# A fused attention and ternary feed-forward block on eight cores: maxima split after the transpose, exponentials' remainders in four parts, halved waits in the tail, and a new hand-written order

## The chip, the cores and the metric

The kernel runs on the 8 cores of one Trainium2 chip, each with its own share of the batch and no exchange between cores. The time is the device time of the slowest core in microseconds (us). One execution was profiled; its trace is that of the slowest core, core 3.

## The reference

There are 32 sequences of 128 tokens with 256 features. Each goes through a layer norm, a self-attention with 16 heads of 16 features (stage A below), a cross-attention over a context (stage B), a feed-forward of 1024 inner features (stage C), and a gated feed-forward with weights rounded to -1, 0, 1 and activations rounded to 8 bits (stage E):

```python
a = _mha(x, x, x, ..., tgt_mask);                 x = _ln(x + a, ln1_g, ln1_b)
a = _mha(x, encoder_output, encoder_output, ...); x = _ln(x + a, ln2_g, ln2_b)
f = relu(x @ ff_w1 + ff_b1) @ ff_w2 + ff_b2;      return _ln(x + f, ln3_g, ln3_b)
...
gate = silu(_bitlinear(x, w_gate)); up = _bitlinear(x, w_up)
return _bitlinear(gate * up, w_down)
```

`_mha` is softmax(q k / 4 + mask) v, and `_bitlinear` quantises each row of its input by that row's largest magnitude.

## The kernel before

Each core has 4 sequences, taken as two groups (g = 0, 1) of two (b = 0, 1). Nothing is scheduled at run time. A table `ORDER` lists, for each engine, the steps in which it issues its instructions, written as `group:stage.step.b.part`; every engine runs its list strictly in order and waits on semaphores for what it needs. The engines are PE (TensorE), ACT (ScalarE), DVE (VectorE), POOL (GpSimd) and SP (issues DMAs). A table `BANK` says which of three PSUM banks (`lin_A`, `lin_B`, `lin_C`) a step's product goes to, and a step waits until the bank's earlier user has been read. A table `FILL` puts unused matmuls (`occupy`, L678, 512 columns, result overwritten) ahead of named PE steps, after the wait for the bank and before the wait for the data.

The steps that the prediction follows, for one sequence:

- Start: `Ap.norm`/`Ap.N` (norm), `Ap.T` (transpose), `Ap.Q`, `Ap.K`, `Ap.V`; `Bp.K`, `Bp.V` are the context's keys and values, `Bp.T`, `Bp.Q` the queries of stage B. `set.rows` and `set.spread` bring the biases through DRAM into `brows` and `brows_qk`; `set.bv.0`, `set.bv.1` fold value biases into rows. Q and K are split into high and low halves by ACT and DVE and copied by SP (`inQ`, `inK`, L625) into stacks `stk_Q`, `stk_K`, whose unused rows DVE clears first (`set.zero.0` to `set.zero.3`, L1092).
- `smax.b.q`: PE makes the scores of four heads (L802 or L805, then L809) in one of two banks, DVE reduces them to negated maxima `nm` (L1174). Four of them make a sequence.
- `M.b`: the maxima are split into a high and a low bf16 part on DVE (L1182, L1184), PE transposes both (L820), ACT copies the result to `mT` (L1019).
- `scores.b.h`: PE makes 8 heads' scores transposed, minus the maxima (L834, L839, L841). ACT takes the exponential twice, in f32 (`e`, L1012) and f16 (`ehi`, L1014); POOL subtracts them to get the f16 remainder `elo` (L1408). `values.b.h` multiplies both with the values (L857 to L860).
- `O.b`, `W.b`, `N.b`: transpose, projection, residual and norm. The norms' square root is a power on POOL (L1399).
- `C.T`, `C.F.b.j` (two halves of the inner features, one evacuated by ACT, one by DVE), `C.F2.b` (second product), `C.stats`, `C.apply`.
- `E.norm`, `E.quant` (ACT L1030), `E.TQ` (transpose), `E.GU.b.j` (gate and up products of two halves, j = 0, 2 gate through ACT's tanh, 1, 3 up), `E.R`/`E.Q2` (row maximum and second quantisation, ACT L1037 in two halves), `E.DN.b.0`, `.1` (transposes, L915), `E.DN.b.2` (down product, L919) and the output DMA.

Matmuls that matter here are f32 operands of 256 columns (L701), which cost twice the issue time of a bf16 matmul as wide.

## Time and profile before

| | us |
|---|---|
| median of 3 runs (lowest, highest) | 185.87 (185.07, 186.68) |
| the profiled execution | 186.81 |
| its span on core 3, first to last instruction | 185.0 |
| spans of the 8 cores | 179.9 to 185.0 |
| PE busy on core 3 | 156.4 (85% of the span) |
| DVE, ACT, POOL busy | 125.7, 83.3, 61.0 |

The profiled execution is 1.81 us longer than its span, and 0.94 us above the median of the runs. PE's busy share is an average: it is low in the first quarter and in the last 20 us, and close to full between 107 and 165 us.

### The profile page before, as it was taken

What the parts mean: (1) busy time and instruction counts of PE and PEld (TensorE: products, weight loads), DVE (VectorE), ACT (ScalarE), POOL (GpSimd) and SP (SyncE); (2) the same over time, 40 slices, a digit from 0 to 9 for tenths busy, and PEclk for the clock granted to TensorE, in tenths of its full rate; (3) what the DMA queues carried; (4) which work ended last, traced back from release to release, by engine and by line L of the source; (5) the groups of instructions that cost most, each with busy time, mean ns of one, the idle gap of its engine ahead of it and who ended that gap; (6) DMA issues with size and microseconds to landing.
All of it is one profiled execution on the core that took longest, in us unless ns stands there. A gap on an engine that the chain in (4) does not pass through costs nothing.

```text
span 185.0 us, 3700 instructions; the slowest of 8 cores (179.9 to 185.0 us)
## 1 busy us (share of the span) xinstructions
PE 156.4 (85%) x1435; PEld 118.3 (64%) x1435; DVE 125.7 (68%) x322; ACT 83.3 (45%) x117; POOL 61.0 (33%) x63
## 2 busy tenths in 40 slices
...
GB/s 132 186 79 264 127 128 202 57 113 93 76 154 164 367 9 58 250 147 5 0 47 204 94 4 2 4 0 4 0 0 4 0 0 0 34 0 22 6 0 57
DMA packets 8025, 14.29 MB, mean 77 GB/s; under 512 B 1456, under 2 KB 6214, under 8 KB 7369
## 3 DMA queue, kind: packets, MB, share of 16 engines
...
## 4 chain that ended last, share of the span: by engine, by line
PE 60%; issue 13%; DVE 12%; ACT 8%; POOL 5%; POOLq 0%; DVEq 0%; ACTq 0%
PE lin_C L701 12%; PE lin_A L701 7%; PE lin_B L701 7%; PE smax L809 3%; PE st L841 3%; PE st L839 3%; ACT ehi L1014 2%; ACT e L1012 2%; PE smax L805 2%; PE lin_B L909 2%; PE lin_A L678 2%; PE smax L802 1%; PE lin_A L909 1%; PE st L834 1%; POOL brows L1362 1%
## 5 line engine op out<-in xcount | busy, mean ns | idle before, releaser
L1408 POOL TENSOR_TENSOR elo<-e,ehi 128x1024 f16<-128x1024 f32 x16 | 34.1, 2129 | 49.1 <-ACT ehi L1014 48.9
L1399 POOL TENSOR_TENSOR lrs<-lve,neghalf 128x1 f32<-128x1 f32 (+1 forms) x18 | 11.4, 634 | 50.6 <-DVE lve L1144 50.4
L839 PE MATMUL st<-stk_Q,stk_K 128*128 128x128 f16 x128 | 16.9, 219 | 0.5 <-ACT ehi L1014 0.5
L1174 DVE TENSOR_REDUCE nm_A<-smax 128x4 f32<-128x512 f32 x16 | 10.6, 687 | 5.4 <-PE smax L809 5.4
L809 PEld LDWEIGHTS smax<-stk_K,stk_Q 128*128 128x128 f16 x128 | 10.4, 102 | 5.1 <-issue 0.8
L1012 ACT ACTIVATE e<-st,xcol 128x1024 f32<-128x1024 f32 x8 | 8.9, 1114 | 10.0 <-PE st L841 10.0
L839 PEld LDWEIGHTS st<-stk_Q,stk_K 128*128 128x128 f16 x128 | 12.5, 98 | 1.2 <-ACT ehi L1014 0.6
L809 PE MATMUL smax<-stk_K,stk_Q 128*128 128x128 f16 x128 | 13.1, 228 | 0.0
L1174 DVE TENSOR_REDUCE nm_B<-smax 128x4 f32<-128x512 f32 x16 | 10.4, 682 | 3.8 <-PE smax L809 3.7
L1012 ACT ACTIVATE e<-st 128x1024 f32<-128x1024 f32 x8 | 8.2, 1025 | 9.2 <-PE st L841 9.2
L678 PE MATMUL lin_B<-identb 128*128 128x512 bf16 x21 | 6.5, 403 | 5.9 <-POOL brows L1362 5.1
L857 PE MATMUL av<-vhi_all,ehi 128*128 128x17 f16 x128 | 11.1, 171 | 0.0
L860 PE MATMUL av<-vhi_all,elo 128*128 128x17 f16 x128 | 11.1, 170 | 0.0
L857 PEld LDWEIGHTS av<-vhi_all,ehi 128*128 128x128 f16 x128 | 10.3, 96 | 0.5
L860 PEld LDWEIGHTS av<-vhi_all,elo 128*128 128x128 f16 x128 | 10.0, 96 | 0.0
L701 PE MATMUL lin_C<-hT_C,w 128*128 128x128 f32 x64 | 9.3, 288 | 0.0
L701 PE MATMUL lin_B<-hT_C,w 128*128 128x128 f32 x64 | 9.3, 288 | 0.0
L802 PE MATMUL smax<-mask_add,ident_huge 128*128 128x512 bf16 x16 | 6.8, 426 | 2.5 <-DVE nm_A L1174 2.5
L1014 ACT ACTIVATE ehi<-st,xcol 128x1024 f16<-128x1024 f32 x8 | 8.9, 1108 | 0.0
L841 PE MATMUL st<-mT_A,head_row 128*128 128x128 bf16 x64 | 8.9, 219 | 0.0
L701 PEld LDWEIGHTS lin_B<-hT_C,w 128*128 128x128 f32 x64 | 8.4, 192 | 0.2
L701 PEld LDWEIGHTS lin_C<-hT_C,w 128*128 128x128 f32 x64 | 8.4, 192 | 0.2
...
## 6 DMA issues: line engine op xcount, KB each, us to landing
...
```

The lines of the kernel that those rows point to most:

```text
L678: eng.matmul(bank, identb[:, :], identb[:, :].unsqueeze(1).to_broadcast([P, 4, P]), start=True, stop=True)
L701: mm = eng.matmul(dst, lhs(k), rhs(k), start=(start and k == 0), stop=(end and k == n_k - 1))
L809: mm = eng.matmul(bank[:, i * P:(i + 1) * P], stk[g, "Q"][:, h, tok], stk[g, "K"][:, h, tok], start=False, stop=True, skip_group_check=True)
L839: eng.matmul(dst, stk[st_.g, "K"][:, h, tok], stk[st_.g, "Q"][:, h, tok], start=(s == "B"), stop=False, skip_group_check=True)
L841: mm = eng.matmul(dst, head_row[:, h, :], mT[s][:, b, :], start=False, stop=True, skip_group_check=True)
L857: eng.matmul(dst, high_e, vhi[s][st_.g][:, b, h, :], start=True, stop=False, skip_group_check=True)
L860: mm = eng.matmul(dst, low_e, vhi[s][st_.g][:, b, h, :], start=False, stop=True, skip_group_check=True)
L1012: eng.activation(e32[:, (n - 1) % 2, :], st[:, :], ACT.Exp, scale=SCORE, bias=mask)
L1014: eng.activation(ehi[:, (n - 1) % NE, :], st[:, :], ACT.Exp, scale=SCORE, bias=mask).then_inc(st_drained, 1)
L1174: eng.tensor_reduce(nm[s][:, b, 4 * part:4 * part + 4], smax[(turn - 1) % 2][:, :].rearrange("p (h k) -> p h k", h=4), AX_X, ALU.max, nega ...
L1399: eng.tensor_tensor(lrs[n][:, a:b], lve[n][:, a:b], neghalf[:, 0:b - a], ALU.pow).then_inc(ln_rstd[n], 1)
L1408: eng.tensor_tensor(elo[:, (k - 1) % NE, :], e32[:, (k - 1) % 2, :], ehi[:, (k - 1) % NE, :], ALU.subtract).then_inc(elo_ready, 1)
```

## The change

1. Maxima: PE now transposes the f32 maxima themselves (16 rows of result). ACT copies them as the high part into rows 0 to 15 of `mT`, DVE writes the low part into rows 32 to 47. DVE's two splitting instructions go, one takes their place, now behind PE and ACT.
2. `elo` is made by four POOL instructions of 256 columns in place of one of 1024, and `values` waits for each quarter by itself.
3. `C.F2` waits for the second half of its input halfway through, `E.DN.b.2` likewise.
4. `E.quant` and the second half of `E.Q2` go from ACT to DVE; the halves have semaphores of their own.
5. `brows` is cleared as f32 (half as many elements), by POOL behind the first norm's power instead of ahead of the start of the other engines (`N_FIRST` 7 instead of 8).
6. The five lists of `ORDER`, the banks, and `FILL` are new. There are 45 unused matmuls in place of 73.

```diff
 FILL = """
-    0:Ap.T=2 1:Ap.T=4 0:Bp.K=3 1:Ap.Q=1 0:A.M.0=1 0:set.mean.0=2 0:A.values.1.0=1 1:Bp.K=1
-    1:A.smax.1.1=2 1:A.values.0.0=2 1:A.scores.1.0=3 0:set.mean.1=1 1:A.scores.1.1=1 0:B.smax.0.0=5
...
+    0:A.M.0=1 0:A.smax.1.1=1 1:A.smax.0.3=1 0:A.W.0=1 1:A.M.0=2 0:set.mean.0=1 1:A.scores.0.0=1
...
+    1:E.GU.0.2=2 1:E.GU.0.3=4 1:E.TQ.1=4 1:E.GU.1.0=4 0:E.DN.1.2=4 1:E.DN.0.0=2 1:E.DN.1.2=1
...
-                eng.wait_ge(max_ready[s], G * st_.g + b + 1)
-                eng.transpose(bank[:, :].bitcast(BF16)[:, 0:P], nm2[s][:, b, :], identb[:, :]).then_inc(fill, 1)
+                eng.wait_ge(smax_drained, count("smax", st_.g, (s, "smax", b, 3)))
+                eng.transpose(bank[0:NH, 0:P], nm[s][:, b, :], ident[:, :]).then_inc(fill, 1)
...
-                eng.wait_ge(elo_ready, n)
                 for i in range(8):
+                    if i % (8 // EPARTS) == 0:
+                        eng.wait_ge(elo_ready, (n - 1) * EPARTS + i // (8 // EPARTS) + 1)
...
-                    for j2 in range(2):
-                        eng.wait_ge(*st_.read(("C", "F", k, j2)))
+                    eng.wait_ge(*st_.read(("C", "F", k, 0)))
...
+                    eng.wait_ge(*st_.read(("C", "F", k, 1)))
...
-                    eng.wait_ge(*st_.read(("E", "DN", k, 1)))
+                    eng.wait_ge(*st_.read(("E", "DN", k, 0)))
                     for f in range(FC):
+                        if f == FC // 2:
+                            eng.wait_ge(*st_.read(("E", "DN", k, 1)))
...
-                    eng.activation(mT[s][:, b, :], bank[:, :].bitcast(BF16)[:, 0:P], ACT.Copy).then_inc(drain, 1)
+                    eng.activation(mT[s][0:NH, b, :], bank[0:NH, 0:P], ACT.Copy).then_inc(max_hi[s], 1)
...
-                if name == "quant":
-
-                    eng.wait_ge(ln_out[4], G * g + k + 1)
-                    eng.activation(q1m[:, k, :], h4[:, k, :], ACT.Identity, scale=c1[:, k:k + 1],
-                                   bias=magic_col[:, 0:1]).then_inc(q_ready, 1)
...
-                    eng.tensor_copy(nm2[s][:, b, 0:NH], nm[s][:, b, :]).then_inc(max_hi[s], 1)
...
-                    eng.tensor_tensor(nm2[s][:, b, NH:2 * NH], nm[s][:, b, :], nm2[s][:, b, 0:NH],
-                                      ALU.subtract).then_inc(max_ready[s], 1)
+                    eng.tensor_tensor(mT[s][LO:MROWS, b, :], bank[0:NH, 0:P], mT[s][0:NH, b, :],
+                                      ALU.subtract).then_inc(drain, 1)
...
+                    eng.tensor_scalar(q1m[:, k, :], h4[:, k, :], c1[:, k:k + 1], MAGIC, ALU.mult, ALU.add).then_inc(q_ready, 1)
...
+                    eng.tensor_scalar(q2m[:, 512:1024], z2[:, 512:1024], s2[:, 0:1], MAGIC, ALU.mult, ALU.add).then_inc(q2_ready[1], 1)
...
-            const(eng.memset(brows[:, :], 0.0))
...
+                    const(eng.memset(brows[:, :].bitcast(F32), 0.0))
...
-                    eng.tensor_tensor(elo[:, (k - 1) % NE, :], e32[:, (k - 1) % 2, :], ehi[:, (k - 1) % NE, :],
-                                      ALU.subtract).then_inc(elo_ready, 1)
+                    for q in range(EPARTS):
+                        at = slice(q * 1024 // EPARTS, (q + 1) * 1024 // EPARTS)
+                        eng.tensor_tensor(elo[:, (k - 1) % NE, at], e32[:, (k - 1) % 2, at], ehi[:, (k - 1) % NE, at],
+                                          ALU.subtract).then_inc(elo_ready, 1)
```

Three places of the new order. First DVE, from the copies of the context's keys to the first maxima; `stk_K0` is the clearing of the key stack of group 0, `smax0` and `smax1` are the two score banks. Before:

```order
L1092 MEMSET stk_K0 64x2048
L1160 SCALAR_TENSOR_TENSOR qk_BK<-lin_A,qk_BK 128x512
L1152 SCALAR_TENSOR_TENSOR vlo_B0<-lin_C,vhi_all 128x512
L1092 MEMSET stk_Q1 64x2048
L1092 MEMSET stk_K1 64x2048
L1174 TENSOR_REDUCE nm_A<-smax0 128x4
L1160 SCALAR_TENSOR_TENSOR qk_AQ<-lin_C,qk_AQ 128x512
L1174 TENSOR_REDUCE nm_A<-smax1 128x4
L1174 TENSOR_REDUCE nm_A<-smax0 128x4
L1174 TENSOR_REDUCE nm_A<-smax1 128x4
L1182 CAST nm2_A<-nm_A 128x16
```

Now, around the same maxima:

```order
L1159 SCALAR_TENSOR_TENSOR qk_AQ<-lin_C,qk_AQ 128x512
L1173 TENSOR_REDUCE nm_A<-smax0 128x4
L1173 TENSOR_REDUCE nm_A<-smax1 128x4
L1173 TENSOR_REDUCE nm_A<-smax0 128x4
L1173 TENSOR_REDUCE nm_A<-smax1 128x4
L1173 TENSOR_REDUCE nm_A<-smax0 128x4
L1178 TENSOR_TENSOR mT_A<-lin_B,mT_A 16x128
L1159 SCALAR_TENSOR_TENSOR qk_AK<-lin_A,qk_AK 128x512
L1099 COPY w_BK<-late 128x256
L1173 TENSOR_REDUCE nm_A<-smax1 128x4
L1091 MEMSET stk_K1 64x2048
```

Two clearings (`stk_K0`, `stk_Q1`) now stand earlier, the one of `stk_K1` has gone behind the sixth reduction, and the context's keys and values (`qk_BK`, `vlo_B0`) behind the first sequence's maxima.

Second PE, the products ahead of the first maxima; `w_BVO,cx0` is `Bp.V`, `cx0,w_BK` is `Bp.K`. Before:

```order
L690 MATMUL lin_C<-w_AVO,res_A 128x256 x2
L701 MATMUL lin_A<-w_AVO,hT_A 128x256 x4
L701 MATMUL lin_C<-w_BVO,cx0 128x256 x4
L678 MATMUL lin_B<-identb 128x512 x4
L744 MATMUL lin_B<-ident,h01 128x128 x4
L678 MATMUL lin_A<-identb 128x512 x3
L701 MATMUL lin_A<-cx0,w_BK 128x256 x2
L709 MATMUL lin_A<-level,brows_qk 128x256
L701 MATMUL lin_A<-cx0,w_BK 128x256 x2
```

Now:

```order
L708 MATMUL lin_C<-level,brows_qk 128x256
L700 MATMUL lin_B<-w_AVO,hT_A 128x256 x4
L700 MATMUL lin_A<-hT_A,w_AK 128x256 x2
L708 MATMUL lin_A<-level,brows_qk 128x256
L700 MATMUL lin_A<-hT_A,w_AK 128x256 x2
L708 MATMUL lin_A<-level,brows_qk 128x256
L743 MATMUL lin_C<-ident,h01 128x128 x4
L700 MATMUL lin_C<-hT_A,w_AQ 128x256 x2
```

`Bp.V`, `Bp.K` and the unused matmuls are gone from this stretch (`Bp.K` and `Bp.V` come after the first scores), and the first group's V now stands ahead of its K.

Third PE, the last steps of the tail; `wgT,q1T` and `wuT,q1T` are the gate and up products, `ident,late` with four matmuls the transposes of `E.DN`. Before, from the transpose of the last sequence's quantised rows on:

```order
L749 MATMUL lin_C<-ident,late 128x128 x2
L909 MATMUL lin_B<-wgT,q1T 128x512 x2
L678 MATMUL lin_C<-identb 128x512
L909 MATMUL lin_C<-wuT,q1T 128x512 x2
L678 MATMUL lin_A<-identb 128x512 x2
L909 MATMUL lin_A<-wgT,q1T 128x512 x2
L915 MATMUL lin_B<-ident,late 128x128 x4
L909 MATMUL lin_A<-wuT,q1T 128x512 x2
L678 MATMUL lin_C<-identb 128x512 x2
L915 MATMUL lin_C<-ident,late 128x128 x4
```

Now:

```order
L677 MATMUL lin_A<-identb 128x512 x4
L748 MATMUL lin_A<-ident,late 128x128 x2
L910 MATMUL lin_A<-wuT,q1T 128x512 x2
L677 MATMUL lin_B<-identb 128x512 x4
L910 MATMUL lin_B<-wgT,q1T 128x512 x2
L677 MATMUL lin_C<-identb 128x512 x4
L922 MATMUL lin_C<-wdT,q2T 128x256 x8
L910 MATMUL lin_A<-wgT,q1T 128x512 x2
L677 MATMUL lin_B<-identb 128x512 x2
L916 MATMUL lin_B<-ident,late 128x128 x4
L910 MATMUL lin_C<-wuT,q1T 128x512 x2
```

The last up product has a bank of its own (`lin_C`; it shared `lin_A` with the gate product ahead of it), there are more unused matmuls, and the down product of group 0's second sequence has moved in between. On DVE the same stretch holds one more gate multiplication of group 1's first sequence than before.

## Rows read from the trace of the kernel before

**Rows 1.** Spans and mean granted TensorE clock, the fastest and the slowest core.

```profile
core 2: 179.9 us, clock 1.000
core 3: 185.0 us, clock 0.979
```

**Rows 2.** Busy time by stage on core 3 (instructions), granted clock, DMA share, GB/s.

```profile
0.00:33.10 33.10, 22.24 (x89) 15.84 (x90) 16.53 (x39) 9.10 (x17) 12.45 (x27) 1.00 0.67 156
33.10:60.00 26.90, 23.45 (x287) 18.00 (x285) 16.50 (x37) 14.33 (x22) 8.51 (x4) 0.94 0.53 112
60.00:107.00 47.00, 40.63 (x449) 29.92 (x448) 37.29 (x84) 26.07 (x30) 21.37 (x14) 1.00 0.43 117
107.00:165.00 58.00, 56.69 (x551) 47.69 (x549) 43.50 (x131) 25.02 (x37) 18.06 (x17) 1.00 0.01 4
165.00:185.00 20.00, 13.36 (x70) 6.85 (x68) 11.86 (x35) 8.76 (x14) 0.59 (x1) 0.89 0.06 20
```

**Rows 3.** Unused matmuls (L678) alone, the same view.

```profile
60.00:107.00 47.00, 10.86 (x39) 3.40 (x39) 1.00 0.43 117
```

**Rows 4.** DVE in order of time at the start (start, duration, idle before, releaser).

```profile
31.35 1.76 DVE L1092 MEMSET stk_Q<- 64x2048 f32 x1 [0.48 <-issue]
33.49 1.76 DVE L1092 MEMSET stk_K<- 64x2048 f32 x1 [0.38 <-issue]
35.29 0.69 DVE L1174 TENSOR_REDUCE nm_A<-smax 128x4 f32<-128x512 f32 x1
...
36.49 1.28 DVE L1174 TENSOR_REDUCE nm_A<-smax 128x4 f32<-128x512 f32 x2
```

**Rows 5.** PE in order of time at the start, to the second sequence's scores.

```profile
15.02 0.40 PE L709 MATMUL lin_C<-level,brows_qk 128*128 128x256 f16 x1 [2.18 <-POOL brows_qk L1390]
...
36.04 0.39 PE L802 MATMUL smax<-mask_add,ident_huge 128*128 128x512 bf16 x1 [1.90 <-DVE nm_A L1174]
...
41.81 0.38 PE L802 MATMUL smax<-mask_add,ident_huge 128*128 128x512 bf16 x1
...
42.69 1.95 PE L701 MATMUL lin_A<-w_AVO,hT_A 128*128 128x256 f32 x8
44.47 0.38 PE L834 MATMUL st<-mask_add,ident_huge 128*128 128x512 bf16 x1
...
48.46 0.38 PE L834 MATMUL st<-mask_add,ident_huge 128*128 128x512 bf16 x1 [0.94 <-ACT mT_A L1019]
```

**Rows 6.** SP's copies to the stacks of group 0, in order of time.

```profile
21.36 3.68 SPq L625 DMA_DIRECT2D stk_K<-qk_AK  x4
...
71.16 3.28 SPq L625 DMA_DIRECT2D stk_Q<-qk_BQ  x4
```

**Rows 7.** POOL in order of time: one remainder, then twice two sums of 256 columns.

```profile
44.09 2.13 POOL L1408 TENSOR_TENSOR elo<-e,ehi 128x1024 f16<-128x1024 f32 x1 [22.44 <-ACT ehi L1014]
...
72.20 3.37 POOL L1428 TENSOR_TENSOR x<-x,ln_all 128x256 f32<-128x256 f32 x2
...
116.81 1.42 POOL L1428 TENSOR_TENSOR x<-x,ln_all 128x256 f32<-128x256 f32 x2
```

**Rows 8.** PE in order of time: stage B's queries, its first maxima in both groups, eight unused matmuls.

```profile
66.94 0.63 PE L744 MATMUL lin_C<-ident,h 128*128 128x128 f32 x4
...
79.03 0.38 PE L805 MATMUL smax<-xrow,huge_row 128*128 128x512 bf16 x1
...
95.19 1.89 PE L678 MATMUL lin_A<-identb 128*128 128x512 bf16 x8
...
102.02 0.38 PE L805 MATMUL smax<-xrow,huge_row 128*128 128x512 bf16 x1
...
161.80 0.81 PE L678 MATMUL lin_C<-identb 128*128 128x512 bf16 x3
```

**Rows 9.** DVE in order of time: the last sequence's centring, the last output.

```profile
166.38 0.35 DVE L1258 TENSOR_SCALAR late<-x,lmv 128x256 f32<-128x256 f32 x1
...
182.38 0.48 DVE L1318 SCALAR_TENSOR_TENSOR late<-lin_B,od,x 128x256 f32<-128x256 f32 x1 [2.69 <-PE lin_B L919]
```

More of the change, by code:

```diff
@@ L146 @@
-        1:E.DN.1.1
+        0:set.w.1 0:set.w.0 0:Ap.T 0:set.bv.0 0:Ap.Q 0:Ap.K 0:set.w.4 0:Ap.V 1:Ap.T 1:Ap.Q 0:set.bv.1
+        1:Ap.K 0:A.M.0 0:set.w.5 0:A.scores.0.0 0:A.scores.0.1 0:A.M.1 0:Bp.K 0:Bp.V 0:set.gate
+        0:A.scores.1.0 1:Ap.V 0:A.scores.1.1 0:set.abs.0 1:A.M.0 0:set.abs.1 1:A.scores.0.0 0:Bp.T
+        0:set.scale.0 0:Bp.Q 1:A.scores.0.1 1:A.M.1 1:Bp.K 1:A.scores.1.0 1:Bp.V 0:set.abs.2
+        1:A.scores.1.1 0:B.M.0 0:B.scores.0.0 0:set.scale.1 0:B.scores.0.1 1:Bp.T 1:Bp.Q 0:B.M.1
@@ L147 @@
+        0:set.scale.2 0:B.scores.1.0 0:B.scores.1.1 1:B.M.0 0:C.T.0 1:B.scores.0.0 1:B.scores.0.1
+        0:C.F.0.0 0:C.T.1 1:B.M.1 0:C.F.1.0 1:B.scores.1.0 0:E.TQ.0 1:B.scores.1.1 0:E.GU.0.0 0:E.GU.0.2
+        1:C.T.0 1:C.F.0.0 0:E.TQ.1 1:C.T.1 0:E.GU.1.0 0:E.Q2.0 1:C.F.1.0 0:E.DN.0.0 0:E.GU.1.2 1:E.TQ.0
+        0:E.DN.0.1 1:E.GU.0.0 0:E.Q2.1 0:E.DN.1.0 1:E.GU.0.2 1:E.TQ.1 0:E.DN.1.1 1:E.GU.1.0 1:E.Q2.0
+        1:E.GU.1.2 1:E.DN.0.0 1:E.DN.0.1 1:E.Q2.1 1:E.DN.1.0 1:E.DN.1.1
     """,
     "DVE": """
-        0:set.rows 0:Ap.norm 0:set.w.0 0:set.w.1 0:Ap.N 0:set.zero.0 0:set.w.4 1:Ap.norm 0:Ap.Q
@@ L165 @@
-        1:C.apply.1 1:E.GU.0.2 1:E.norm.1 1:E.GU.0.3 1:E.quant.1 1:E.R.0 0:E.DN.1.2 1:E.Q2.0 1:E.GU.1.0
-        1:E.GU.1.1 1:E.GU.1.2 1:E.R.1 1:E.GU.1.3 1:E.Q2.1 1:E.DN.0.2 1:E.DN.1.2
+        0:Ap.norm 0:set.rows 0:Ap.N 0:set.w.1 0:set.zero.0 0:set.w.0 1:Ap.norm 0:set.zero.1 0:Ap.Q
+        1:Ap.N 0:set.zero.2 0:Ap.K 0:set.mask 0:Ap.V 0:set.bv.0 1:Ap.Q 0:A.smax.0.0 0:A.smax.0.1
+        0:A.smax.0.2 0:A.smax.0.3 0:A.smax.1.0 0:A.M.0 1:Ap.K 0:set.w.5 0:A.smax.1.1 0:set.zero.3
+        0:A.smax.1.2 0:A.smax.1.3 0:set.w.4 0:set.bv.1 0:A.M.1 0:Bp.K 1:A.smax.0.0 0:set.gate 0:Bp.V
@@ L171 @@
[L171 to L174 removed]
+        0:Ap.norm 0:set.const 0:set.spread 1:Ap.norm 0:set.heads 0:A.scores.0.0 0:A.scores.0.1
+        0:A.scores.1.0 0:A.scores.1.1 0:C.base 0:A.W.0 0:A.W.1 1:A.scores.0.0 1:C.base 1:A.scores.0.1
@@ L175 @@
+        1:A.scores.1.0 1:A.scores.1.1 1:A.W.0 0:B.scores.0.0 1:A.W.1 0:B.scores.0.1 0:B.scores.1.0
+        0:B.W.0 0:B.scores.1.1 1:B.scores.0.0 1:B.scores.0.1 0:B.W.1 0:C.stats.0 0:E.norm.0
+        1:B.scores.1.0 1:B.W.0 1:B.scores.1.1 0:C.stats.1 0:E.norm.1 1:B.W.1 1:C.stats.0 1:E.norm.0
+        1:C.stats.1 1:E.norm.1
     """,
     "SP": """
-        0:set.load.x 0:set.rows 0:set.load.4 0:set.load.2 0:set.load.6 0:Ap.inQ 0:Ap.inK 0:set.load.10
-        1:Ap.inQ 1:Ap.inK 0:set.bv.0 0:set.load.cx 0:set.bv.1 0:set.load.ln 0:Bp.inK 0:set.load.11
```

165 lines of the change are left out of this document (76 added, 89 removed).

## The prediction

> **What bounds the kernel now.** I read the spans first: the profile is of the slowest core, and cores differ by 5 us at the same program, with the granted clock at 1.000 on the fastest and 0.979 on the slowest [rows 1]. Then the busy time by stage [rows 2]. The reader should see three regimes. Up to 33.1 us PE is two thirds busy and waits for loads, norms and biases. From 60 to 107 us it is busy 40.6 of 47.0 us, but 10.86 of that are 39 unused matmuls [rows 3]: this stretch is really short of ready work. From 107 to 165 us PE is busy 56.7 of 58.0 us [rows 2], with few unused matmuls, so there only less work or a better beginning helps. In the last 20 us every engine waits for the next: a chain through DVE, ACT and PE of the last sequence. So the time is set by how early the attention chains of the two groups begin, then by PE, then by that last chain.
>
> An unused matmul costs 0.216 us of PE: eight take 1.89 us and three 0.81, so five take 1.08 [rows 8]. All 73 make 15.8 us, all 45 of the new kernel 9.7. They stand between two waits, so one that fills a wait costs nothing, and removing it alone gains nothing. I therefore do not book these 6.1 us as such, but follow when the chains begin.
>
> **The start.** Before, DVE clears the last two stacks from 31.35 to 35.25 us, 1.76 us each, and only then reduces the first maxima, at 35.29 [rows 4]; PE waits 1.90 us for it [rows 5]. The order moves two clearings into DVE's gaps of the first 22 us and the last one behind the sixth reduction, and takes `Bp.K` and `Bp.V` out of the way. What is late next is the stack of K. The first norm no longer waits behind the clearing of `brows` (DVE's first instruction moves from 5.1 us to the arrival of x), but the bias rows are split 0.4 us later, behind that norm, and the biases end PE's first wait at 15.02 us [rows 5], so Q's end moves by +0.4, not by the norm's gain. V, 1.78 us at the full clock [rows 5], now stands ahead of K: K ends near 22.3 instead of 20.7 us. Its copies took SP from 21.36 to 25.04 [rows 6], and some 4 us to land; 1.6 us later they have landed near 30.2. PE has then done everything else ahead and starts the maxima at about 30.4, DVE at 30.9. Four reductions of 0.64 us [rows 4] end at 33.5. Transpose, ACT's copy and DVE's low part follow, and the first scores end near 36.1, where before they end at 41.81 [rows 5]: a lead of **5.7 us**.
>
> **The middle, as a lead at stations.** By the second sequence's first scores, 48.46 us [rows 5], the new order has put `Bp.K`, `Bp.V` under the exponentials and the maxima, where PE waited or ran at the lower clock. I get 42.6, a lead of 5.9, but PE owes group 1's V less one set of maxima (1.78 - 0.44 = 1.3 us). Next comes stage B's transpose in group 0, 66.94 us [rows 8]. Ahead of it stood the first group-1 scores' second half, `Bp.K` of group 1 and a set of maxima, together 3.7 us of PE work, which now come later. Of these 3.7, about 1.1 go to waits for the projection, and 2.6 become lead: 58.6, a lead of 8.3, owing 3.7. Then queries, copies and first maxima of stage B: the copies took SP 3.28 us from 71.16 [rows 6], and the maxima start at 79.03 [rows 8] behind five unused matmuls (1.1 us), now two (0.4). PE now has group 1's scores to do while the copies land. I get 68.7, a lead of 10.3, owing 1.5. To group 1's first maxima of stage B, at 102.02 [rows 8], twelve unused matmuls ahead of two waits and four ahead of these maxima fall to a few, but the chain of DVE (rounding the weights, maxima, norms) takes as long as before. I get 92.7, a lead of 9.3, with one set of scores (0.9) already done.
>
> From there PE is full. Before, the last feed-forward product ends at 161.8 us [rows 8]. The new order has 0.9 us less to do by then, has moved 2.0 us of stage E (a transpose, a gate product, a down product with its transposes) behind that product, and has one unused matmul less (0.2): 161.8 - 9.3 - 0.9 - 2.0 - 0.2 = 149.4. Against this I set 2.5 us of new waits: DVE is busy 43.5 of 58.0 us there [rows 2], gets a little more to do in a shorter time, and is in order too. That gives 151.9.
>
> **The smaller edits.** Per sequence, stage and group (8 times) the maxima lose two DVE instructions and two hand-overs, about 0.4 us, and gain one of 16 rows behind ACT, between 0.17 us and, if a reduction of 0.69 [rows 4] is just ahead of it, 0.9. That is -0.2 to +0.5 each, and I take 0: PE has other work. Four quarters of `elo`: the whole takes 2.13 us, and a sum of 256 columns 0.71 (1.42 for two) or, at 72.20, 1.69 (3.37 for two) [rows 7]. So a quarter lies between 0.53 and 1.69; I take 0.6, near a quarter of the whole, since it is the same operation on the same tiles. `values` then starts 1.5 us earlier; the whole ends 0.3 us later, on an engine with a busy third. None of the waits of PE in these rows is for `elo`, so I book nothing for it; its cover is the work of the other group. The halved wait of `F2` hides behind a full PE: nothing. What DVE takes over from ACT costs it 0.35 us per first quantisation [rows 9] and, for twice the columns, between 0.35 and 0.70, say 0.55, per second one: 3.6 us in all, of which 0.9 lies in the tail.
>
> **The tail.** Before, from the end of the last feed-forward product at 161.8 to the end of the last output sum at 182.86 it is 21.1 us [rows 8, 9]. DVE carries it. The new order puts one gate multiplication (0.7) and an output sum (0.5) more in front of the last norm's chain, and both of its quantisations (0.9). In return the last quantisation runs in two halves at once on two engines (-0.7), the last down product starts with its first half (-0.3), the hand-over to ACT for the first quantisation goes (-0.3), and the last up product has its own bank and need not wait for the gate multiplication (-0.6). That is +0.2, so 21.3 us. Nine of the added unused matmuls stand where PE waits for DVE, so nothing for them. The last output sum ends at 173.2 us; the output's DMA and the end take 2.1 us as before (182.86 to 185.0).
>
> **The sum.** 175.3 us of span. The profiled execution took 1.81 us more than its span and the median of the runs 0.94 less than that execution: 175.3 + 1.8 - 0.9 = 176.2. I forecast **176.2 us**, 5.2% below 185.87.
>
> **Rivals.** *The lead of the middle is lost, the start's remains.* The walk counts no hand-over twice and lets every wait overlap. If DVE, busy 37.3 of 47.0 us between 60 and 107 [rows 2], sets the pace there, only the start's lead less its debt (5.9 - 1.3 = 4.6) remains: 185.9 - 4.6 = 181.3 us. For it: DVE's share is second only to PE's and it is in order. Against it: PE's 39 unused matmuls there show room, and DVE waits too.
>
> *The clock falls.* After PE's waits at the first maxima the granted clock is 0.94 on average from 33.1 to 60 us, and 0.89 in the tail [rows 2]; both times the lower of its two levels, 1.2 instead of 2.4 GHz, for some microseconds. That costs 0.06 x 26.9 x 1.0 = 1.6 us of PE's work at the first place. In the stretch with 39 unused matmuls it stays at 1.00. If each of five places that lose four or more of them pays 1.6 us, it is 8 us: 184.2, no change. Against it: PE has real work in most of these places now. By the Trainium skill, page "TensorE: Matmul & The Clock Gate", Part 1, throttled is the default state and activity releases it; by that rule, removing matmuls that keep PE active is a risk, and leaving them cost only PE time. The granted clock of rows 2 falls after waits, as the rule says; no row shows the middle without the fillers.
>
> *POOL becomes the bound: slower.* If a quarter of `elo` costs 1.69 us as the sums at 72.20 did [rows 7], the sixteen remainders take 64 x 1.69 = 108 us, with the norms' powers and other sums about 124. They must fit between the first exponentials (38 us) and the last values, before near 135 us: 97 us. POOL would end 27 us late, near 203 us. It decides from (97 - 16) / 64 = 1.27 us per quarter. At 72.20 DVE was rounding 2048-column tiles in SBUF, and at 116.81 not, which explains the two prices; `elo` itself never showed the higher one (2.13 us a piece). The Trainium skill, page "SBUF — State Buffer", section "SBUF: two separate sides", says that DVE and POOL take a shared port pair as an exclusive lock for a whole instruction. The two prices agree; by that rule the new quantisations on DVE could hold up a quarter each, 8 times, not 64.
>
> **How the numbers follow.** Chances: forecast (171 to 180 us) 0.65; lost middle (180 to 183) 0.19; clock (183 to 186) 0.09; POOL or another new bound, slower, 0.07. Within 1%, 184.0 to 187.7, is about what a measurement of this kernel cannot tell from no change; faster by more holds the first two, 0.84; same 0.09; slower 0.07. The lower end of the range: no new waits (-2.5), a steady clock in the tail (-1.1, as the fastest core hints [rows 1]) and a full low price of the maxima (8 x -0.2): 171.1, so 171. The upper end takes in the lost middle with one more fall of the clock: 181.3 + 1.6 = 182.9, so 183.
>
> **What would show it.** First reduction near 31 us, first scores ending near 36; stage B's first maxima near 69 and 93; end of the last feed-forward product near 152; tail near 21 us; quarters of `elo` at 0.6 us; granted clock 1.00 between 60 and 107 us. I am wrong if PE's idle time from 40 to 107 us is as long as before's idle and fillers together, if K's stack lands after 33 us, or if a quarter costs over 1 us.

## The result and the profile after

After takes **176.49 us** (175.85 to 178.07, 4 runs) against 185.66 before, a ratio of **0.953**, 95% interval 0.944 to 0.962. Forecast were 176.2 us and a range of 171 to 183. The total is right; the parts of the sum are not, and their errors cancel. Each ratio here and below is to executions of before taken alongside the run in question, without those in which the cores of one die ran longer at a lower clock, so it is not the quotient of the times shown. The profiled execution took 178.07 us, 1.8 more than its span of 176.3. It is the longest of the four, 1.6 above their median where 0.9 was booked, and its span is 1.0 longer than the 175.3 forecast: two more errors that cancel.

Spans and granted clock by core:

```profile
core 3: 173.8 us, clock 1.000
...
core 5: 176.3 us, clock 1.000
...
core 7: 171.2 us, clock 0.999
```

Cores still differ by 5 us, but the clock is no longer part of it [rows 1]. In this execution the slowest core is core 5. Busy time by stage on it, with the same columns as [rows 2], the stages cut at the same work:

```profile
0.00:30.00 30.00, 14.47 (x51) 10.52 (x51) 15.85 (x36) 7.83 (x15) 11.48 (x27) 1.00 0.57 138
30.00:55.00 25.00, 24.34 (x260) 18.62 (x261) 17.95 (x32) 12.89 (x19) 10.04 (x16) 1.00 0.71 181
55.00:98.00 43.00, 37.52 (x462) 29.39 (x460) 32.93 (x79) 28.73 (x32) 24.56 (x36) 1.00 0.52 116
98.00:152.00 54.00, 53.30 (x534) 46.26 (x535) 41.30 (x126) 18.80 (x28) 19.89 (x32) 1.00 0.01 1
152.00:176.40 24.40, 17.79 (x105) 9.60 (x103) 18.41 (x53) 9.69 (x16) 1.14 (x2) 1.00 0.07 23
```

The granted clock is 1.00 in every stage, also where it was 0.94 and 0.89. Unused matmuls alone in the third stage, which answer to [rows 3]:

```profile
55.00:98.00 43.00, 4.58 (x14) 1.07 (x13) 1.00 0.52 116
```

Now the stations on PE of core 5, in order of time, which answer to [rows 5, 8]:

```profile
15.76 0.40 PE L708 MATMUL lin_C<-level,brows_qk 128*128 128x256 f16 x1 [2.20 <-POOL brows_qk L1389]
...
17.87 3.62 PE L700 MATMUL lin_B<-w_AVO,hT_A 128*128 128x256 f32 x8
...
25.80 1.10 PE L700 MATMUL lin_C<-hT_A,w_AQ 128*128 128x256 f32 x4 [1.83 <-ACT hT_A L579]
...
29.92 1.13 PE L700 MATMUL lin_A<-hT_A,w_AK 128*128 128x256 f32 x4 [1.06 <-DVE carrier L1107]
...
32.83 0.38 PE L801 MATMUL smax<-mask_add,ident_huge 128*128 128x512 bf16 x1
...
37.49 0.38 PE L833 MATMUL st<-mask_add,ident_huge 128*128 128x512 bf16 x1
...
45.52 0.38 PE L833 MATMUL st<-mask_add,ident_huge 128*128 128x512 bf16 x1
...
62.25 0.38 PE L743 MATMUL lin_C<-ident,h 128*128 128x128 f32 x2
...
73.57 0.38 PE L804 MATMUL smax<-xrow,huge_row 128*128 128x512 bf16 x1
...
98.17 0.39 PE L804 MATMUL smax<-xrow,huge_row 128*128 128x512 bf16 x1 [0.53 <-DMA stk_Q<-qk_BQ]
...
148.75 3.62 PE L700 MATMUL lin_A<-w,late 128*128 128x256 f32 x16
```

The last row is the last feed-forward product. Of the waits in brackets the walk had the first, for the biases; the other three it did not have. Last, DVE's first reductions and its two new quantisations, and POOL's quarters and sums, which answer to [rows 4, 9] and [rows 7]:

```profile
33.47 3.49 DVE L1173 TENSOR_REDUCE nm_A<-smax 128x4 f32<-128x512 f32 x5 [2.92 <-PE smax L808]
...
160.20 0.35 DVE L1265 TENSOR_SCALAR late<-late,c 128x256 f32<-128x256 f32 x1
...
170.22 0.49 DVE L1310 TENSOR_SCALAR late<-late,s 128x512 f32<-128x512 f32 x1
...
173.63 0.48 DVE L1317 SCALAR_TENSOR_TENSOR late<-lin_C,od,x 128x256 f32<-128x256 f32 x1 [2.41 <-PE lin_C L922]
```

```profile
62.68 2.56 POOL L1409 TENSOR_TENSOR elo<-e,ehi 128x256 f16<-128x256 f32 x4 [1.44 <-ACT ehi L1017]
65.20 1.41 POOL L1429 TENSOR_TENSOR x<-x,ln_all 128x256 f32<-128x256 f32 x2
...
87.76 3.92 POOL L1409 TENSOR_TENSOR elo<-e,ehi 128x256 f16<-128x256 f32 x4 [1.20 <-ACT ehi L1017]
```

Side by side (us; start unless it says end; core 3 is the core of the profile before):

| station | before, core 3 | forecast | after, core 3 | after, core 5 |
|---|---|---|---|---|
| first reduction | 35.29 | 30.9 | 30.90 | 33.47 |
| first scores, end | 41.81 | 36.1 | 36.2 | 38.8 |
| second sequence's scores | 48.46 | 42.6 | 42.94 | 45.52 |
| stage B's transpose | 66.94 | 58.6 | 59.58 | 62.25 |
| stage B's first maxima | 79.03 | 68.7 | 70.91 | 73.57 |
| the same in group 1 | 102.02 | 92.7 | 95.70 | 98.17 |
| last feed-forward product, end | 161.8 | 151.9 | 149.75 | 152.2 |
| last output sum, end | 182.86 | 173.2 | 171.65 | 174.1 |

One number makes the kernels comparable without the luck of their starts: on each core, the time from the start of the first scores to the start of the last down product. After has 134.8 to 135.4 us on all 8 cores, though the first scores start anywhere from 32.28 to 37.49. Before has 139.6 to 142.2, with 139.6 on the cores whose clock is 1.000. So a late start is carried to the end one for one, and the change is worth 2.6 us ahead of the first scores (medians 37.14 and 34.57) and 5.8 behind them (medians 140.84 and 135.00), 4.6 against the cores at 1.000. This span, called **the run behind the start** below, is given for each experiment; it is from one profiled execution, over 8 cores. Starts vary more: the three experiments below that keep the old order have medians of 37.6 to 38.6 at the first scores, those with the new order and no change at the start 33.8 to 35.2.

### The profile page after: what moved, and what is told of

Same layout as the page of the kernel before. It is cut to its first block, busy times and chain, and to the rows that moved or that the text cites. A ratio compares the mean times of both kernels' runs of the same rounds, so it can differ in the third digit from the quotient of the medians.

```text
span 176.3 us, 3693 instructions; the slowest of 8 cores (171.2 to 176.3 us)
## 1 busy us (share of the span) xinstructions
PE 147.4 (84%) x1407; PEld 114.4 (65%) x1407; DVE 126.4 (72%) x322; ACT 77.9 (44%) x109; POOL 67.1 (38%) x111
## 4 chain that ended last, share of the span: by engine, by line
PE 66%; DVE 15%; DMA 8%; issue 4%; ACT 3%; SPq 2%; POOL 1%; DVEq 0%; POOLq 0%
PE lin_A L700 13%; PE lin_B L700 12%; PE lin_C L700 8%; PE st L838 3%; PE st L840 3%; PE smax L808 3%; DMA brow<-e 2%; DMA stk_Q<-qk_BQ 2%; DMA x<-in_x 2%; PE st L833 2%; DMA brows<-brow 2%; PE smax L804 2%; PE smax L801 2%; DVE nm_A L1173 2%; PE lin_C L910 2%
## 5 line engine op out<-in xcount | busy, mean ns | idle before, releaser
L1409 POOL TENSOR_TENSOR elo<-e,ehi 128x256 f16<-128x256 f32 x64 | 43.3, 708 | 47.9 <-ACT ehi L1017 47.9
L808 PEld LDWEIGHTS smax<-stk_K,stk_Q 128*128 128x128 f16 x128 | 9.8, 98 | 4.4
L808 PE MATMUL smax<-stk_K,stk_Q 128*128 128x128 f16 x128 | 12.4, 219 | 0.0
L743 PE MATMUL lin_C<-ident,h 128*128 128x128 f32 x16 | 2.9, 311 | 8.6 <-DVE h L1330 8.6
L700 PE MATMUL lin_C<-hT_A,w_AQ 128*128 128x256 f32 x16 | 6.0, 519 | 3.7 <-DVE w_AQ L1099 1.9
L1017 ACT ACTIVATE ehi<-st 128x1024 f16<-128x1024 f32 x8 | 8.2, 1022 | 0.0
L840 PE MATMUL st<-mT_B,head_row 128*128 128x128 bf16 x64 | 8.0, 219 | 0.0
```

The costliest lines, as they stand in the source:

```text
L700: mm = eng.matmul(dst, lhs(k), rhs(k), start=(start and k == 0), stop=(end and k == n_k - 1))
L808: mm = eng.matmul(bank[:, i * P:(i + 1) * P], stk[g, "Q"][:, h, tok], stk[g, "K"][:, h, tok], start=False, stop=True, skip_group_check=True)
L840: mm = eng.matmul(dst, head_row[:, h, :], mT[s][:, b, :], start=False, stop=True, skip_group_check=True)
L1017: eng.activation(ehi[:, (n - 1) % NE, :], st[:, :], ACT.Exp, scale=SCORE, bias=mask).then_inc(st_drained, 1)
L1409: eng.tensor_tensor(elo[:, (k - 1) % NE, at], e32[:, (k - 1) % 2, at], ehi[:, (k - 1) % NE, at], ALU.subtract).then_inc(elo_ready, 1)
```

## The experiments

**Order without instructions.** Before, with the `ORDER`, `BANK` and `FILL` of after. DVE's `M` steps fall away (the split is part of `smax.b.3` there), and `E.quant` stands on ACT ahead of `E.TQ`.

```diff
-    0:Ap.T=2 1:Ap.T=4 0:Bp.K=3 1:Ap.Q=1 0:A.M.0=1 0:set.mean.0=2 0:A.values.1.0=1 1:Bp.K=1
...
+    0:A.M.0=1 0:A.smax.1.1=1 1:A.smax.0.3=1 0:A.W.0=1 1:A.M.0=2 0:set.mean.0=1 1:A.scores.0.0=1
...
```

> The new order, banks and unused matmuls, with the old instructions (split ahead of the transpose, elo whole, both quantisations on ACT, whole waits). Theory A (the order makes the gain: the chains begin earlier and PE then is full): 177.5 to 180, i.e. 6 to 8 of the 9.2 us; first scores start within 1 us of after on the same core. Theory B (the instructions make the gain, by a shorter chain from maxima to values): 182.5 or more.

Measured: 189.53 us, ratio 1.013 (1.008 to 1.019): no faster than before, 1.3% slower. The run behind the start is 144.4 to 147.4 us, though the first scores start as early as in after (median 34.4). My theory A falls. The trace of its core 1 says why; this is all engines in order of time at stage B's first maxima:

```profile
74.93 2.12 POOL L1409 TENSOR_TENSOR elo<-e,ehi 128x1024 f16<-128x1024 f32 x1 [2.12 <-ACT ehi L1015]
75.01 2.07 DVE L1183 CAST nm_B<-nm_B 128x16 bf16<-128x16 f32 x1
...
77.11 0.17 DVE L1185 TENSOR_TENSOR nm_B<-nm_B 128x16 bf16<-128x16 f32 x1
...
77.43 0.27 PE L821 MATMUL lin_C<-identb,nm_B 128*128 128x128 bf16 x1 [2.51 <-DVE nm_B L1185]
```

A cast of 16 columns, next to its twin of 0.17 us, takes 2.07 us: it ends when POOL's remainder ends. The profile shows that as a busy DVE, not as a wait. PE then waits 2.51 us. The clock adds to it: on this core it is 0.89 on average from these first maxima to those of group 1, where after has 1.00. In the kernel before the same thing stands at one place where PE then waits, and the prediction passed over it, since PE looked full from there on (core 3):

```profile
103.56 2.41 DVE L1221 SCALAR_TENSOR_TENSOR h<-res_B,lrs,ln_all 128x256 f32<-128x256 f32 x1
103.56 2.13 POOL L1408 TENSOR_TENSOR elo<-e,ehi 128x1024 f16<-128x1024 f32 x1
...
106.07 0.41 PE L737 MATMUL lin_A<-ident,h 128*128 128x128 f32 x2 [1.47 <-issue]
```

The norm's last step takes 2.41 us, where the median of its kind is 0.485, and the transpose of stage C behind it starts 1.47 us late.

**Before, with quarters alone.**

```diff
-                    eng.tensor_tensor(elo[:, (k - 1) % NE, :], e32[:, (k - 1) % 2, :], ehi[:, (k - 1) % NE, :],
-                                      ALU.subtract).then_inc(elo_ready, 1)
+                    for q in range(EPARTS):
+                        at = slice(q * 1024 // EPARTS, (q + 1) * 1024 // EPARTS)
+                        eng.tensor_tensor(elo[:, (k - 1) % NE, at], e32[:, (k - 1) % 2, at], ehi[:, (k - 1) % NE, at],
+                                          ALU.subtract).then_inc(elo_ready, 1)
```

> Before, with the remainders in quarters and values waiting for each quarter, nothing else. Prediction's term: 185.7, no change. Theory C: the 2.41 us DVE instruction ahead of the first C.T takes 1.1 us or less, PE's 1.47 us wait there falls below 0.5, and the time is 184 to 185.2. Theory B: 182 or less.

Measured: 183.94 us, ratio 0.985 (0.980 to 0.990), and the run behind the start 138.1 to 138.5. At the same place, on core 2:

```profile
102.22 1.48 POOL L1412 TENSOR_TENSOR elo<-e,ehi 128x256 f16<-128x256 f32 x2
102.22 0.95 DVE L1223 SCALAR_TENSOR_TENSOR h<-res_B,lrs,ln_all 128x256 f32<-128x256 f32 x1
...
103.27 0.30 PE L738 MATMUL lin_A<-ident,h 128*128 128x128 f32 x1
```

2.41 has become 0.95, and PE's wait is gone. Theory C holds, with a little more than it allowed. By the medians of the run behind the start it is 2.7 us; of these 1.2 are the clock, which falls in the tail of before on cores 1, 3, 5 and 7 (its run is 139.6 on the cores at 1.00) and here on none. Where PE waited, a remainder in one piece cost not that `values` came later (PE never waits for `elo` in the profile before) but how long it held DVE.

**After, with whole remainders.**

```diff
-EPARTS = 4
+EPARTS = 1
```

> After, with each remainder in one POOL instruction of 1024 columns again. Prediction's term (PE never waits for elo): 176.5, no change. Theory C (a whole remainder of 2.13 us holds a DVE instruction that works in SBUF alone for up to 1.9 us, as 2.41 instead of 0.49 us ahead of the first C.T in before): some such DVE instructions of 1.5 to 2.5 us appear, 177 to 178.5. Theory B: 180 or more.

Measured: 179.66 us, ratio 0.959 (0.953 to 0.965), run behind the start 135.9 to 137.6. The total cannot tell it from after; the run behind the start can: quarters are worth about 1 us here (medians). The DVE instructions of 1.5 to 2.5 us that I expected are not there, but for one rounding of the weights, 3.03 us against 1.23 for its twin (core 1); so after has few places left where a hold hurts.

**Instructions without order, twice.** After's instructions with the `ORDER`, `BANK` and `FILL` of before; DVE's `M` steps had to be put in. First as late as the old PE order allows, then at two places ahead of the rounding and of a norm:

```diff
-        0:set.clip.0 1:A.M.1 0:set.mean.1 1:A.values.0.1 0:B.smax.0.0 0:B.smax.0.1 1:A.O.0 0:B.smax.0.2
+        1:A.M.1 0:set.clip.0 0:set.mean.1 1:A.values.0.1 0:B.smax.0.0 0:B.smax.0.1 1:A.O.0 0:B.smax.0.2
...
-        1:B.smax.1.2 0:B.W.1 1:B.smax.1.3 0:B.N.1 0:C.F2.0 0:C.stats.0 1:B.M.1 1:B.values.0.1
+        1:B.smax.1.2 0:B.W.1 1:B.smax.1.3 1:B.M.1 0:B.N.1 0:C.F2.0 0:C.stats.0 1:B.values.0.1
```

> The old order, banks and unused matmuls, with the new instructions (DVE's low part placed as late as the old PE order allows). Theory A: 183.5 to 187, since the start and the middle stay where they were. Theory B: 180 or less. If the two halves need each other, this one and the other are both above 182.

> The old order with the new instructions as before, but DVE's low part directly behind the last reduction or the steps that PE issues ahead of its transpose, not behind the rounding of the weights. If the 3.6% of the first version came from that place (PE waited 2.82 us for the low part behind 2.93 us of rounding), this one is 184 to 187.5. If the longer chain PE, ACT, DVE itself is too slow for the old order, it stays above 189.

Measured: 193.3 us, ratio 1.036 (1.031 to 1.041), run behind the start 147.3 to 147.8; and 190.24 us, ratio 1.021 (1.011 to 1.032), run 143.5 to 147.1. Neither half of the change is faster than before, and the whole is 4.7% faster: they need each other. In the second version PE waits 2.9 us in all for DVE's low part ahead of two sets of scores of stage A (core 0), where before waits 0.9 for ACT's copy (core 3). With the new split the hand-overs from PE to ACT to DVE stand between the last maxima and the scores, and the old order has nothing to put under them. That quarters alone gain and the whole set of edits loses, with these waits, points at the split; the split alone in the old order was not run.

**Order and quarters.** The first kernel with the diff of the second.

> The new order with the old instructions, but the remainders in quarters. Theory D (what the new order lacked is that a whole remainder holds DVE's cast of the maxima, 2.07 instead of 0.17 us): casts of 0.7 us at most, 178.5 to 182. Theory E (the old order of the two parts, both ahead of the transpose, is what fails in the new order): 185 or more.

Measured: 185.76 us, ratio 0.999 (0.995 to 1.003), run behind the start 141.7 to 145.0. Theory D falls: quarters shorten the casts to 0.6 us, and that is not enough. Most of what is left is in the next one.

**After, with the old split.**

```diff
-                eng.wait_ge(smax_drained, count("smax", st_.g, (s, "smax", b, 3)))
-                eng.transpose(bank[0:NH, 0:P], nm[s][:, b, :], ident[:, :]).then_inc(fill, 1)
+                eng.wait_ge(max_ready[s], G * st_.g + b + 1)
+                eng.transpose(bank[:, :].bitcast(BF16)[:, 0:P], nm2[s][:, b, :], identb[:, :]).then_inc(fill, 1)
...
+                    eng.tensor_copy(nm2[s][:, b, 0:NH], nm[s][:, b, :]).then_inc(max_hi[s], 1)
+                    eng.wait_ge(max_hi[s], G * g + b + 1)
+                    eng.tensor_tensor(nm2[s][:, b, NH:2 * NH], nm[s][:, b, :], nm2[s][:, b, 0:NH],
+                                      ALU.subtract).then_inc(max_ready[s], 1)
```

> After, with the maxima split on DVE ahead of the transpose again (cast and subtraction in SBUF, both parts transposed), all else as after, quarters too. The prediction took the split at 0 (between -0.2 and +0.5 us for each of 8): then 175 to 178. Theory G (the split in SBUF is what the new order cannot bear: its two instructions can be held by a quarter each, and stand between the last reduction and PE at places where PE has nothing else): 181 to 185, with PE waiting 1 us or more for the split at three or more of the 8 transposes.

Measured: 183.07 us, ratio 0.985 (0.979 to 0.992), run behind the start 139.2 to 142.2, 6.5 us above after by the medians. Theory G holds. Both instructions of the split can be held by a quarter each, and PE has nothing else (core 1, all engines in order of time, then PE's waits: sum, times, longest):

```profile
76.28 1.92 POOL L1414 TENSOR_TENSOR elo<-e,ehi 128x256 f16<-128x256 f32 x3 [1.68 <-ACT ehi L1019]
76.36 0.62 DVE L1181 CAST nm_B<-nm_B 128x16 bf16<-128x16 f32 x1
...
77.01 0.59 DVE L1183 TENSOR_TENSOR nm_B<-nm_B 128x16 bf16<-128x16 f32 x1
```

```profile
PE lin_C L821 <- DVE nm_B L1183: 2.8, 2, 1.5
...
PE lin_A L821 <- DVE nm_B L1183: 1.2, 1, 1.2
```

These waits, at three of the 8 transposes, are 4.1 us in all; DVE's instructions ahead of them are 2.2 us longer than their twins of 0.17, so about half of the waiting is the hold. The clock adds to it. With these waits it falls in the stages that were at 1.00 in after (core 1; columns as in [rows 2]):

```profile
29.15:60.69 31.54, 29.50 (x314) 22.30 (x312) 23.75 (x54) 16.15 (x23) 13.13 (x20) 0.95 0.72 172
60.69:99.53 38.84, 32.98 (x396) 25.49 (x394) 28.39 (x62) 24.45 (x28) 21.55 (x31) 0.96 0.47 96
99.53:156.00 56.47, 54.71 (x536) 47.50 (x536) 42.44 (x128) 19.32 (x28) 19.94 (x33) 0.97 0.01 1
```

How much is waiting and how much the clock can be estimated from the cores of this one profile, since it fell on some of them only. The first stretch, from the first scores to stage B's first maxima, takes 36.4 us at least where it stays at 1.00 and 37.7 to 37.8 where it falls (after: 36.0 to 36.1); the second, to those of group 1, 25.9 (one core) and 27.3 to 27.7 (24.6, median); the third, to the end of the last feed-forward product, 54.9 and 56.4 to 56.6 (54.0). So the waits cost 0.4 + 1.3 + 0.9 = 2.6 us, and the falls 1.3 + 1.7 + 1.5 = 4.5 on a core that has all three. The new split is not held at all: its 8 instructions on core 5 of the profile after take 0.28 us each, also the three that run beside a quarter (at 45.0, 70.0 and 78.8; columns: shortest, median and longest in ns, first and last start):

```profile
L1178 DVE TENSOR_TENSOR mT_A<-lin_C,mT_A x2: 279/280/282, 45.0 to 70.0; 16x128 bf16<-16x128 f32 x2
L1178 DVE TENSOR_TENSOR mT_B<-lin_C,mT_B x2: 281/281/281, 78.8 to 102.7; 16x128 bf16<-16x128 f32 x2
```

It reads one operand from a PSUM bank, and PE reads the maxima themselves. No run has the old split without any hold, so what its place alone costs in this order is not shown.

**After, quantisations on ACT again.**

```diff
+                if name == "quant":
+                    eng.wait_ge(ln_out[4], G * g + k + 1)
+                    eng.activation(q1m[:, k, :], h4[:, k, :], ACT.Identity, scale=c1[:, k:k + 1],
+                                   bias=magic_col[:, 0:1]).then_inc(q_ready, 1)
...
-                    eng.tensor_scalar(q2m[:, 512:1024], z2[:, 512:1024], s2[:, 0:1], MAGIC, ALU.mult, ALU.add).then_inc(q2_ready[1], 1)
```

> After, with the first quantisation and both halves of the second back on ACT. Prediction's terms: DVE saves 3.6 us, of which 0.9 in the tail, but the tail loses the two hand-overs and the overlap of the halves (0.3 and 0.7 per last sequence): 176 to 178, tail from the last feed-forward product to the last output sum 0 to 1 us longer. If DVE was full behind 107 us: below 175.5.

Measured: 177.58 us, ratio 0.955 (0.948 to 0.961), run behind the start 135.5 to 136.0, 0.65 us above after; the total cannot tell them apart. From the end of the last feed-forward product to the last output sum it takes 22.4 us on all cores, where after takes 21.9, and from group 1's first maxima of stage B to there 54.5, where after takes 54.0. So moving the quantisations to DVE gains 0.5 in the tail, where the prediction's terms for it come to 0.1 (0.7 + 0.3 - 0.9), and another 0.5 ahead of it, where it had nothing.

**After without unused matmuls.**

```diff
-FILL = """
...
+FILL = ""
```

> After without its 45 unused matmuls. The prediction: one that fills a wait costs nothing and removing it alone gains nothing: 175.5 to 177. Clock rival: PE's longer idle stretches let the granted clock fall, so mean clock 0.95 to 0.98 and 179 to 184.

Measured: 177.47 us, ratio 0.955 (0.951 to 0.960), by the total not to be told from after. The run behind the start can tell them: 134.8 to 136.8, by the medians 1.2 above after. The tail of its core 1, then the stretch from the first scores to stage B's first maxima on core 1 and on core 0:

```profile
151.00:175.10 24.10, 14.71 (x78) 8.14 (x76) 17.68 (x52) 9.77 (x16) 1.14 (x2) 0.84 0.07 23
```

```profile
36.52:71.96 35.44, 33.00 (x397) 26.69 (x395) 25.98 (x56) 22.68 (x30) 19.68 (x30) 1.00 0.73 170
...
33.89:71.01 37.12, 34.67 (x398) 27.75 (x396) 25.98 (x56) 22.68 (x30) 19.68 (x30) 0.95 0.70 164
```

Core 1 is the exception. On the other seven cores the clock falls once in this stretch, to 0.95 on average, and it takes 36.6 to 37.1 us; after takes 36.0 to 36.1 at 1.00. In the tail it falls on all eight (0.84 on core 1), and from the last feed-forward product to the last output sum they take 21.8 to 22.9 us, after 21.9. So the unused matmuls cost 0.6 us in this stretch where the clock holds without them and save 0.6 to 1.1 where it falls: all 45 are worth 1.2 us of the run. The clock rival's price falls (179 to 184 us expected), its mechanism does not.

**Three earlier starts.** If a lead is carried one for one, the start is the place to gain. The bias rows go to DRAM and back; on core 5 of after their write is issued at 6.11 us and the read at 10.69, behind 1.3 MB of loads. First I moved V ahead of Q, its weights ahead of the bias rows, a clearing behind V and the second value bias behind the first four maxima:

```diff
-        0:Ap.T 0:Ap.Q 0:Ap.V 0:Ap.K 1:Ap.T 1:Ap.Q 0:set.bv.0 1:Ap.K 0:set.bv.1 0:A.smax.0.0 0:A.smax.0.1
+        0:Ap.T 0:Ap.V 0:Ap.Q 0:Ap.K 1:Ap.T 1:Ap.Q 0:set.bv.0 1:Ap.K
+        0:A.smax.0.0 0:A.smax.0.1 0:A.smax.0.2 0:A.smax.0.3 0:set.bv.1 0:A.smax.1.0 0:A.M.0 0:A.smax.1.1
```

> After, with the first group's V on PE ahead of its Q (its weights loaded ahead of the bias rows), one clearing on DVE behind V, and the second value bias on PE behind the first four maxima. Theory F (a lead at the first scores reaches the end one for one, as the cores' own starts do: 27.63 to 32.83 us at the first maxima against 167.3 to 172.5 at the last product): first maxima 2 to 4 us earlier on the same kind of core, 172.5 to 174.5. Rival (later waits swallow it): 176 to 177.

Measured: 176.33 us, ratio 0.949 (0.943 to 0.954), run behind the start 134.7 to 135.4; no gain that shows. The weights ahead made the bias wait end later (14.75 to 16.66 us, after 12.93 to 15.76). So the second version loads less ahead of the rows, not more: `cx` and the second x go behind them. It also puts K ahead of V and moves two clearings and the second value bias.

```diff
-            eng.dma_start(cx[0][:, :, :], ctx_t[0]).then_inc(cx_in[0], 16)
...
+                    if n == 4:
+                        eng.dma_start(cx[0][:, :, :], ctx_t[0]).then_inc(cx_in[0], 16)
```

> After, with the context's and the second group's inputs loaded behind the bias rows, the clearing behind both weight copies, K ahead of V on PE, one clearing behind V, and the second value bias ahead of the first transpose of maxima. Theory F (the bias rows set the start, their write waits behind 512 KB of loads that nobody needs yet, and a lead at the first scores reaches the end): bias wait ends at 11.5 to 13.5 us, first maxima at 25.5 to 28, time 172.5 to 174.8. Rival (copies into the stacks, 1 MB at some 120 GB/s behind Q, or later waits swallow it): 175.5 to 177.

Measured: 175.63 us, ratio 0.944 (0.940 to 0.949), run behind the start 135.2 to 135.5. The bias wait now ends at 11.4 to 12.0 us on all cores, but the first maxima still start from 26.54 to 29.76. On core 5:

```profile
29.76 0.38 PE L803 MATMUL smax<-mask_add,ident_huge 128*128 128x512 bf16 x1 [2.51 <-DMA stk_Q<-qk_AQ]
```

The loads put behind the rows now stood ahead of the copies into the stacks. The third version moves one pair of weights and the context behind those copies:

```diff
-        0:set.rows 0:set.load.x 0:set.load.2 0:set.load.6 0:set.load.4 0:Ap.inQ 0:Ap.inK 1:Ap.inQ
+        0:set.rows 0:set.load.x 0:set.load.2 0:set.load.6 0:Ap.inQ 0:Ap.inK 0:set.load.4 1:Ap.inQ
```

> The second earlier start, with the weights of the context's projections (512 KB) and the context (256 KB) loaded behind the first group's copies into the stacks, and ACT's copy of those weights behind the first transposed maxima. In the second earlier start the bias wait ended at 11.4 to 12.0 us on all cores, but the first maxima began at 26.5 to 29.8, where PE waited up to 2.51 us for the copies. Theory F: first maxima at 25.5 to 27.2 on all cores, slowest core 1.5 to 2.5 us earlier, 173.2 to 174.6. Rival (the transfers taken out delay the context's keys, or later waits swallow it): 175 to 177.

Measured: **173.13 us**, ratio **0.931** (0.926 to 0.937), the fastest kernel of this study. On core 1, SP's write and read of the rows and PE's two stations:

```profile
5.92 0.78 SPq L632 DMA_DIRECT2D brow<-e  x2
...
7.80 0.22 SPq L635 DMA_DIRECT2D brows<-brow  x1
...
12.03 0.42 PE L710 MATMUL lin_C<-level,brows_qk 128*128 128x256 f16 x1
...
26.24 0.38 PE L803 MATMUL smax<-mask_add,ident_huge 128*128 128x512 bf16 x1 [0.54 <-issue]
```

From write to read it is 1.8 to 2.6 us on the 8 cores, 3.3 to 4.6 in after; the first maxima start from 25.2 to 26.7 us on all cores, and the spans differ by 1.9 us (169.0 to 170.9), not 5.1. The run behind the start is 135.2 to 135.9: of 3.9 us of lead at the first scores (medians), 0.5 are lost. Theory F holds, but for these 0.5.

## Why the prediction came out right, step by step

- **The start: failed in size.** On core 3 the walk meets the station (36.1 forecast, 36.2). But core 3 was the latest starter before and is not after; the time is that of the slowest core, and between the slowest ones the lead is 3.0 us, not 5.7; between medians 2.6. On both cores the walk missed two waits of PE, 1.83 us for ACT, which copies the transposed rows behind K and V, and 1.06 for DVE behind the value bias. Core 3 meets the station all the same, by luck: the first set of K's products ends near 20.8 us there, not 22.3, though V takes 2.35 us and not the 1.78 booked. (By the walk's own terms, 0.4 for the biases and 1.78 for V, K would have ended 2.2 us later than before, not the 1.6 booked.) Core 5 is 2.6 us behind core 3, since its bias wait ends 1.4 later and V takes 3.42 us to the next product. The step that failed is "1.6 us later they have landed ... PE has then done everything else ahead": PE was the late one, not the stack.
- **The middle: failed in size.** A lead of 9.3 us at group 1's first maxima; on core 3 it is 6.3, on core 5 3.9. The added lead that I gave the new order between the first scores and there, 3.6 us, is 0.8 on core 3 and 0.9 on core 5.
- **The full stretch: wrong in kind.** From there to the end of the last feed-forward product I forecast 59.2 us against 59.8 before, with 2.5 us of new waits on top. It takes 54.0. The work moved out (0.9 and 2.0) and the one unused matmul less are about as booked: PE is busy 57.2 of 59.8 us before and 53.5 of 54.0 after, 3.7 less where 3.1 were booked. The rest of the 5.2 us against my term is that the 2.5 us of new waits did not come, and that 2.1 of the old idle time went, the 1.47 us at stage C's first transpose among it. I had written "From there PE is full" of the time behind 102.02 us and backed it by a stretch that begins at 107 [rows 2]; that wait ends at 106.07, and its cause, a DVE instruction of five times its length, stood in the trace.
- **The smaller edits taken at nothing: wrong.** "That is -0.2 to +0.5 each, and I take 0" for the split: it is worth 6.5 us in the new order, the clock with it, or 0.8 per split. "None of the waits of PE in these rows is for `elo`, so I book nothing": quarters are worth 1.5 us in the old order at the same clock (139.6 and 138.1) and 2.7 with it, and at the place shown that is because a remainder holds DVE, which PE waits for. By the Trainium skill, page "SBUF — State Buffer", section "Who interferes with whom", a DVE instruction with two SBUF inputs contends with a POOL instruction that reads SBUF, and a cast can contend with POOL when it runs in a mode that takes both port pairs; an instruction with at most one SBUF input outside these modes and, on trn2, a reduction do not; whichever is issued first blocks the other for its whole length. The trace agrees: 2.07 for the cast, 2.41 for the norm's step, 0.28 for the low part that reads PSUM, 0.68 for every reduction of the maxima. I had used that rule for POOL's price alone, and asked what DVE does to the quarters, not what a remainder does to DVE.
- **The order as the cause: wrong by itself.** I gave the lead to the lists and the small edits nothing. Neither alone is faster than before. The order moves the maxima under the exponentials, where POOL works; with the new split, which is not held there, that becomes a gain.
- **The tail: right in the number, by luck.** 21.3 us forecast, 21.9 on all cores. But the 21.1 that the sum started from holds a fall of the clock that after does not have. From the end of the last feed-forward product to the last output sum, cores 3 and 2 of before and core 5 of after:

```profile
161.80:182.86 21.06, 15.78 (x81) 7.99 (x79) 14.50 (x42) 10.25 (x17) 1.14 (x2) 0.92 0.04 12
...
157.94:177.79 19.85, 14.27 (x81) 7.41 (x79) 14.49 (x42) 10.12 (x17) 1.14 (x2) 1.00 0.04 13
...
152.20:174.10 21.90, 17.59 (x104) 9.47 (x102) 18.19 (x53) 9.69 (x16) 1.14 (x2) 1.00 0.06 19
```

  At 1.00 the tail has grown by 2.1 us, where the terms add up to 0.2. DVE is busy 3.7 us longer in it, where 2.1 were booked. The order alone, with the old instructions, makes it 22.8 at 1.00, 3.0 more, where its terms (0.7 + 0.5 - 0.6) come to 0.6. The quantisations cost 0.35 and 0.49 (0.35 and 0.55 forecast).
- **Rivals.** POOL's quarters take 0.64 each, as forecast (0.6), and 0.98 on average at the one place beside DVE's rounding, where the longest takes 1.65; POOL is 38% busy and not the bound. The clock did not fall in the middle; without the unused matmuls it falls once on seven of the 8 cores and the run is 1.2 us longer, not 8. The lost middle did happen in part, and was made up later.

Unsettled: which of the edits besides the split and the quarters makes the 2.6 us between order and quarters (144.0) and after with the old split (141.5). About 1.0 of it lies between the last feed-forward product and the last down product and 1.7 in the full stretch, at the same clock; the quantisations, taken back alone, give 0.3 and 0.5 there, and no run takes back the halved waits. The shares of waiting, hold and clock in the split's 6.5 us are estimates from the cores of one execution.
